# Fused-weight products of a sparse-attention and MoE kernel: from four row strips of 32 to whole-array matmuls

### What is the reference?

```python
# x: (4, 2048, 256) fp32; one transformer block, 16 heads of 16 columns
q = heads(ln(x) @ Wq.T + bq);  k = heads(ln(x) @ Wk.T + bk);  v = heads(ln(x) @ Wv.T + bv)
q_proj = q.reshape(B, T, 256) @ Wproj.T      # after the head transpose: each row of q.reshape
k_proj = k.reshape(B, T, 256) @ Wproj.T      # gathers 16 tokens of one head
z_k, z_q = k_proj, q_proj                    # one scalar position for each (token, head)
ctx_i = sum_j max(0, 1 - |zq_i - zk_j| / bw_h) * v_j / T        # for each head
x = x + ln(ctx)
# then a mixture of experts (64 experts, top 8, capacity 128, one shared expert) and a residual
```

### What was edited?

The fused products are cut another way. Before, a unit `("M", p, hh, cc, j)` used 32 of the 128 rows of `wqk` and `BD` (strip `j`, two of the 8 blocks) and yielded 16 phases x 32 columns. Now a unit `("M", p, hh, cc, tq)` uses all 128 rows and yields 4 phases (`4*tq` to `4*tq+3`) x 128 columns. Both cuts have 32 units of 512 output columns. The units are ordered by `tq`, so that a quarter of the phases is ready after 8 units: the stores to HBM and the z matmuls wait for their own quarter and no longer for all units. ScalarE copies out the units with `cc == 0` and VectorE those with `cc == 1` (16 and 16; before 24 and 8). The x transposes stand at other places among the units.

```diff
 def fused_units():
-    return [("M", p, hh, cc, j) for p in range(2) for hh in range(2) for cc in range(2) for j in range(4)]
+    return [("M", p, hh, cc, tq) for tq in range(4) for p in range(2) for hh in range(2) for cc in range(2)]

 def front0_order():
-    o = m[0:16] + x[0] + m[16:24] + x[1] + m[24:32] + x[2] + x[3]
+    o = m[0:12] + x[0] + m[12:16] + x[1] + m[16:22] + x[2] + m[22:28] + x[3] + m[28:32]
...
         def fused_piece(unit):
-            _, p, hh, cc, j = unit
-            return view(T0, 512 * cc + 256 * p + 128 * hh + 32 * j, [[1024, 16], [1, 32]])
+            _, p, hh, cc, tq = unit
+            return view(T0, 4096 * tq + 512 * cc + 256 * p + 128 * hh, [[1024, 4], [1, 128]])
...
-            for unit in fused_units():
-                k, m = use[unit]
-                sp.wait_ge(empty[k], m + 1)
             for tq in range(4):
+                for unit in fused_units()[8 * tq:8 * tq + 8]:
+                    k, m = use[unit]
+                    sp.wait_ge(empty[k], m + 1)
                 sp.dma_start(MD[4 * tq:4 * tq + 4].rearrange("t p c -> p t c"),
...
-                elif tt == 0:
-                    for kk, mm in [use[u] for u in fused_units()]:
+                elif tt % 4 == 0:
+                    for kk, mm in [use[u] for u in fused_units()[2 * tt:2 * tt + 8]]:
                         pe.wait_ge(empty[kk], mm + 1)
...
         def tensor_fused(unit):
-            r = slice(32 * j, 32 * j + 32)
-            pe.matmul(ps[k][:, :], wqk[p][r, hh, 128 * cc:128 * cc + 128], BD[r, :, 32 * j:32 * j + 32],
+            pe.matmul(ps[k][:, :], wqk[p][:, hh, 128 * cc:128 * cc + 128], BD[:, 4 * tq:4 * tq + 4, :],
                       start=True, stop=True).then_inc(full[k], 1)
...
-                elif unit[0] == "M" and unit[4] != 3:          # ScalarE
+                elif unit[0] == "M" and unit[3] == 0:
-                    act.activation(fused_piece(unit), view(ps[k][:, 0:1], 0, [[32, 16], [1, 32]]), ACT.Copy).then_inc(empty[k], 1)
+                    act.activation(fused_piece(unit), view(ps[k][:, 0:1], 0, [[128, 4], [1, 128]]), ACT.Copy).then_inc(empty[k], 1)
...
-                elif unit[0] == "M" and unit[4] == 3:          # VectorE
+                elif unit[0] == "M" and unit[3]:
-                    dve.tensor_copy(fused_piece(unit), view(ps[k][:, 0:1], 0, [[32, 16], [1, 32]])).then_inc(empty[k], 1)
+                    dve.tensor_copy(fused_piece(unit), view(ps[k][:, 0:1], 0, [[128, 4], [1, 128]])).then_inc(empty[k], 1)
```

### Where does the old version spend its time?

The page is one execution under the profiler, slowest core; times in us unless marked ns, Lnnn a source line. Parts: engine busy times, 40 slices in busy tenths (PEclk is TensorE's granted clock), DMA queues, the critical chain, the costliest instruction groups (busy, mean ns, idle before and its releaser), DMA issues.

```text
span 2476.3 us, 30196 instructions
## 1 busy us (share of the span) xinstructions
PE 1950.5 (79%) x11666; PEld 773.3 (31%) x11666; DVE 2017.2 (81%) x2888; ACT 1960.9 (79%) x1285; POOL 464.6 (19%) x331
## 2 busy tenths in 40 slices
PE   7689889788678788877888888768888884899920
PEld 4333233233112232221222322212332223677720
DVE  4597887887999898999898988999988986644348
ACT  2598998898999999999899999999999980122223
POOL 1110100100320000015010000141000001276754
PEclk9899999899899999998899999989999995798965
DMA  6325244335120202131212020312111008477779
GB/s 218 130 78 212 71 162 145 126 120 176 43 94 22 90 18 94 33 113 34 94 30 81 20 105 22 119 43 79 63 52 50 27 14 237 118 188 182 177 195 313
DMA packets 182038, 259.24 MB, mean 105 GB/s; under 512 B 22280, under 2 KB 162184, under 8 KB 173704
## 3 DMA queue, kind: packets, MB, share of 16 engines
q1 hardware_dynamic: 167408, 237.83, 28.8%
q0 software_dynamic: 12288, 18.88, 4.4%
q10 hardware_dynamic: 2200, 0.60, 0.1%
HBM read 187.25 MB, written 70.03 MB: 104 GB/s over the span
## 4 chain that ended last, share of the span: by engine, by line
ACT 34%; PE 33%; DVE 23%; issue 4%; DMA 3%; POOL 3%; SPq 1%; DVEq 0%; POOLq 0%; ACTq 0%
ACT TB L1036 32%; PE ps L860 10%; DVE TB L1342 8%; PE ps L765 5%; PE ps L803 4%; DVE TB L1366 4%; PE ps L810 3%; DVE st L1084 2%; PE ps L953 2%; DVE TB L1340 1%; POOL rs L1499 1%; POOL ve L1497 1%; PE ps L914 1%; DMA XF<-in_x 1%; PE ps L748 1%
## 5 line engine op out<-in xcount | busy, mean ns | idle before, releaser
L1036 ACT ACTIVATE TB<-ZB,nzk 128x2048 f32<-128x2048 f32 x937 | 1792.7, 1992 | 145.1 <-PE ps L860 97.3
L860 PE MATMUL ps<-TB,V 128*32 128x512 f32 x8192 | 1102.4, 638 | 301.2 <-DVE TB L1342 286.4
L1342 DVE TENSOR_SCALAR TB<-TB 128x2048 f32<-128x2048 f32 x937 | 1134.2, 1232 | 134.5 <-ACT TB L1036 131.0
L860 PEld LDWEIGHTS ps<-TB,V 128*32 128x32 f32 x8192 | 207.4, 112 | 1033.6 <-DVE TB L1342 655.3
L1497 POOL TENSOR_SCALAR ve<-mv 128x4 f32<-128x4 f32 x64 | 81.7, 1276 | 1205.2 <-DVE mv L1088 1205.2
L803 PE MATMUL ps<-XF,wsgu 128*128 128x512 f32 x512 | 265.8, 645 | 7.7 <-ACT XF L994 6.4
L1366 DVE SCALAR_TENSOR_TENSOR TB<-ZB,kz 128x2048 f32<-128x2048 f32 x87 | 214.8, 2470 | 6.0 <-PE ps L860 6.0
L1063 ACT ACTIVATE ZB<-ps 128x128 f32<-128x128 f32 x64 | 17.8, 278 | 188.0 <-PE ps L953 188.0
L803 PEld LDWEIGHTS ps<-XF,wsgu 128*128 128x128 f32 x512 | 93.7, 200 | 159.9 <-issue 139.3
L1340 DVE TENSOR_SCALAR TB<-TB,kz 128x2048 f32<-128x2048 f32 x87 | 122.7, 1410 | 0.0
L1499 POOL TENSOR_TENSOR rs<-ve,mhalf 128x4 f32<-128x4 f32 x64 | 113.4, 1772 | 5.3
(11 more groups left out here) (176 smaller groups left out, 1558.7 us busy)
## 6 DMA issues: line engine op xcount, KB each, us to landing
ZB<-zq_rows SPq DMA_DIRECT2D x64, 1024.0 KB, 7.1
scr<-fused_w SPq DMA_DIRECT2D x48, 512.0 KB, 3.6
TB<-in_egu_w SPq DMA_DIRECT2D x44, 256.0 KB, 3.5
y_rows<-zero SPq DMA_DIRECT2D x20, 512.0 KB, 4.9
fused_w<-TB SPq DMA_DIRECT2D x4, 2048.0 KB, 13.5
TB<-y_rows SPq DMA_DIRECT2D x16, 512.0 KB, 8.6
XF<-in_x SPq DMA_DIRECT2D x24, 256.0 KB, 3.1
v_rows<-scr SPq DMA_DIRECT2D x24, 256.0 KB, 2.1
```

The lines of the kernel that those rows point to most:

```text
L860: ins = pe.matmul(ps[c][32 * j:32 * j + 32, :], V[:, o:o + 32], tile(t)[:, 512 * c:512 * c + 512], start=(kb == 0), stop=(kb == KB - 1))
L1036: act.activation(tile(e), zrow(head), ACT.Abs, bias=nzk[b][:, kb * H + g:kb * H + g + 1], scale=1.0).then_inc(s_abs, 1)
L1342: dve.tensor_scalar(T, T, 1.0, 1.0, ALU.min, ALU.subtract).then_inc(s_bump, 1)
```

### What were the times without the change?

| what | value |
|---|---|
| time, median of 3 runs | 2477.32 us (2476.76 to 2478.42) |
| the profiled execution: its own time | 2478.42 us |
| the profiled execution: span | 2476.3 us |
| busy TensorE / VectorE / ScalarE / GpSimd | 79% / 81% / 79% / 19% of the span |
| mean granted TensorE clock | 0.907 of full speed |
| fused products (L832), first to last | 16.5 to 35.0 us |
| z of batch 0 (L765) | 38.55 to 66.36 us |
| first distance on ScalarE (L1036) | 78.83 us |

### What happened to the run time?

Run time went up by 0.52%.

The changed kernel takes 2490.03 us (median of 4 runs, 2488.68 to 2493.73) against 2477.87 us: 1.0052 times the kernel before, 95% interval 1.0034 to 1.0069, or 12.2 us more. The profiled execution took 2490.41 us, with a span of 2489.1 us. Timed once more beside other runs of the kernel before it was 1.0044 times as long (1.0032 to 1.0057, 2491.82 against 2479.39 us). All 23 runs of the changed kernel on record lie between 2477.97 and 2495.08 us, with a median of 2490.55.

A forecast was written before the change was run, and what follows sets the result against it. The prediction took TensorE to bound the span from the last weight load's landing (16.49 us) to first z (38.55 us). Plus 12.2, minus 0.5, minus 0.3 gave about plus 11.4: 2488.7 us, range 2485.0 to 2492.5.

The forecast's parts named there:

- nothing later has slack for the delay: After the fused products: x transposes, bias, z and everything later follow in TensorE's order, so the whole delay shifts them too.
- The feared way out: At batch 1's x load: it lands at 95.38 us unshifted, its wait swallows the delay, time about 2477.5; chance of same 0.05.
- The price of the fused products: On TensorE before z: 64 fused records at 0.435 us each take 27.8 us against 15.6, plus 12.2.
- what comes back around them: Around the fused products before z: minus 0.5 us from waiting for fewer products, minus 0.3 from transposes losing gaps.
- the price of a record: On TensorE: a fused record on 128 rows costs 0.435 us, as in z at the full 2.4 GHz.
- The price of a strip: Fused products on TensorE: 64 strip records, 1052 ns median, take only 15.6 us because four strips run side by side.
- the finer waits: Just before z: only 8 fused products are waited for at its start, returning some of 0.7 us; minus 0.5.

### Why was the prediction right?

**The main cause.** The kernel became 12.2 us slower because 32 fused products that ran on four row strips at once now run one after the other on the whole array: their records keep TensorE busy for 31.3 us instead of 15.6, in a stretch where z, v and all distances stand behind them. With only the overlap taken away from the kernel before, all products on one strip, z (the products that follow, from which the main part starts) began 41.6 us later and the kernel took 42 us more; that is more than 12 because the lone strips also ran at half rate throughout. With the strips kept and the copies taken in turns by ScalarE and VectorE, z began 1.4 us later and the time rose by 1.2 us, which its interval does not tell from nothing.

**Direction, path and total.** The forecast was 2488.7 us in a range of 2485.0 to 2492.5; 2490.03 us was measured. It held that nothing later has slack for the delay. The trace agrees: z +12.3 us, first distance +12.0, whole time +12.2. The feared way out, that the 14.50 us wait for the x load of batch 1 would swallow the delay, did not come: the wait was 12.75 us in the changed kernel. In the other runs, whose z began anywhere from 38.88 to 80.12 us, it was 12.30 to 13.61 us, with no order by the delay.

**The terms, by size.** The price of the fused products was put at +12.2 us and was +15.7; what comes back around them was put at -0.8 us and was -2.9 (from first fused record to z, 34.84 against 22.06 us). The step that missed is the price of a record: the forecast used z's pace of 0.435 us for all 64, but until about 22 us they came 0.85 us apart. With 26 matmuls on zeros ahead the pace was 0.43 us from the first record, the 64 records took 28.4 us and z began 3.1 us earlier. That the total came so close is in part luck: one term was 3.5 us too low and the other gave back 2.1 us more than forecast. The Trainium skill, in "TensorE: Matmul & The Clock Gate", section "Why this matters for your kernels", tells the reader to warm the array up before timing matmuls, as otherwise the lower clock is what gets measured; that agrees with the 3.1 us here.

**The half rate in the kernel before.** It was there too: eight transposes took 1.91 us at 25.64 us and 0.88 in the changed kernel, which is part of the 2.9 us that came back. What it cost there is not known. With the same 26 matmuls ahead its z began at 38.88 us, against 38.55: its first strips ran at full rate, but then TensorE waited for VectorE's first copy until 21.55 us in any case, and the granted clock fell to 0.50 from about 20.7 to 31 us.

**The price of a strip.** The forecast took it that only the concurrency is lost. The runs bear this out at half rate, where the two can be compared: with all products on one strip the records came 0.85 to 0.87 us apart, and the full-array records 0.85. No run has a lone strip at full rate. The Trainium skill, in the same section of "TensorE: Matmul & The Clock Gate", states the same: one matmul with 32 rows takes as long as one with 128, and the gain is that the tiles run concurrently. Its 3.07 times for four strips of 512 columns is not shown here, since copies held the strips up. Its "TensorEngine Tiling (Array Packing)" warns under "PSUM Bottleneck" that the copies out of PSUM can become the limit once strips speed TensorE up; the trace agrees, the weight loads of the kernel before waiting on ScalarE and VectorE copies, while in the changed kernel it is the copying engines that idle, 15.3 and 11.3 us.

**What came back before z.** The forecast gave 0.5 us to the finer waits: z waits for a quarter of the products instead of all. z now begins 0.31 us after the start of the last bias record (50.51 to 50.82), where before it began 1.18 us after it (37.37 to 38.55), so 0.9 us came back. But the copies were not what z waited for. From the timeline of the kernel before, the copy groups that end last of the fused products on ScalarE and VectorE, and VectorE's last copy of a transpose:

```profile
33.77 2.55 ACT L1018 ACTIVATE TB<-ps 128x512 f32<-128x512 f32 x5
34.47 1.31 DVE L1308 COPY TB<-ps 128x512 f32<-128x512 f32 x2
37.05 0.69 DVE L1115 COPY XF<-ps 128x512 f32<-128x512 f32 x1 [0.18 <-PE ps L726]
```

All fused products were copied by 36.32 us, 2.2 us ahead of z. The last copy of the transposes, which stood directly before the bias product, ended at 37.74, and z began 0.81 us behind it; in the three other runs with the transposes in that place it was 0.73 to 0.74 us. In the changed kernel four products stand between its last transposes and the bias product. So the new place of the transposes may well have given most of the 0.9 us, and the finer waits are not shown to have given it. Neither was run alone.

**Open.** Strips with copies in turns and the transposes moved as well took 5.8 us more (5.0 when the runs are set at equal mean granted clock), though z came only 1.75 us later and the last distance at the same time as before; what lengthened it is not known. The changed kernel has the same moved transposes, and its time rose by no more than its z was late (12.2 and 12.3 us), so the main cause does not need this.

### What carries over to other kernels?

Before a small-K matmul is made "full", look at whether its strips overlap: the sum of the record durations over their busy time tells it (64 records of 905 ns in 15.6 us give 3.7, and 64 of 643 ns in 31.3 us only 1.3), and the full-array form must then be priced as many times one record, not as a better-used one. Filling rows with the zeros of a block-diagonal operand uses the array, but here it did no more useful work: both cuts have 32 products of 512 columns. And when a stretch follows idle time, take the price of a record from the same stretch, since a record there took twice the time that it took 7 us later.

### What did the runs show of the hardware?

- The granted clock of the windows did not show the half rate at the start of a trace: in the changed kernel it was 1.00 while records of 512 columns came 0.85 us apart and 1.00 when they came 0.43 us apart, and in all eight traces it is 1.00 from 0 us on, even with TensorE idle. After the first fall it does show it: with TensorE busy beforehand in the kernel before, the clock was 0.50 from 20.8 us on and the spacing 0.85 us. By this match, the factor of two, and because keeping TensorE busy beforehand removes it, I take the slow start for the lower of the two levels, 1.2 and 2.4 GHz. At the start of a trace the spacing of the weight loads is the view that shows it.
- Being busy with lone 32-row strips did not raise the rate: from 15.62 to 73.9 us TensorE had next to no idle time and stayed at half rate, the 16 transposes among the strips included, while the 128-row records of the changed kernel were at the full rate from about 22 us on. After the strips came 16 transposes and the bias products of 128 rows, and z ran at 0.435 us a record. Strips side by side did reach the full rate: in the kernel before, eight transposes took 1.91 us at 25.64 us and 1.10 us at 30.97 us, with 16 strip records between them.
- An array already at full rate fell back within strips: with TensorE busy beforehand in the kernel before, the granted clock went from 1.00 to 0.50 at about 20.7 us, half a microsecond into a wait for a copy, and the strips' pace was 0.85 us again until about 31 us. With the copies in turns it was 0.50 from 32.0 to 35.2 us, after TensorE had waited from 29.55 to 31.27 us. Whether the waits or the strips brought it down no run separates.
